# Ids ahead of tables in the load queue, each pair's last gathered unit in two halves, and two lookups' copies split by chunk

## The edit

Three edits. (1) SyncE issues the ids of lookup `u - 2` before table `u` for tables 8 to 11, and the dense features of chunk 0 and the indices of pair 1 after all of these; they were ahead of table 8. (2) The last unit of each pair is gathered with both rows of the first 128 batches first, on semaphores of its own; it is transposed in two steps into the same columns of two PSUM banks (`q14`, then `p`), and copied in two copies; the products of the second chunk wait for the first half in step 0 and for the second in step 4. (3) In the second pair the copies of lookups 2 and 3 are split into one copy for each chunk (`u`, then `v`); the first is made while the products of the other chunk still run.

```diff
--- before.py
+++ after.py
@@ -66,16 +66,16 @@
 FIRST = ("i0 a0 b0 i1 s1 l0 c0 i2 s2 l1 c1 i3 s3 l2 c2 i4 s4 r0 l3 c3 i5 s5 r1 l4 c4 s6 i6 r2 l5 c5 s7 i7 r3 l6 c6 s8 i8 "
          "r4 l7 c7 s9 i9 r5 f l8 c8 s10 i10 r6 l9 c9 s11 i11 l10 c10 r8 j0 l11 c11 r9 e0 e1 e2 e3 r10 j1 "
          "e4 e5 g j2 e6 e7 r11 j3 j4 j5")
-SECOND = ("l0 l1 q12 l2 q13 l3 q14 d0 d1 d2 d3 d4 d5 d6 c2 d7 c3 r0 o0 c0 o1 c1 o2 r1 o3 r2 o4 i6 "
+SECOND = ("l0 l1 q12 l2 q13 l3 q14 d0 p d1 d2 u2 d3 d4 u3 d5 d6 v2 d7 v3 r0 o0 c0 o1 c1 o2 r1 o3 r2 o4 i6 "
           "l4 c4 r3 i7 l5 c5 r4 i8 l6 c6 r5 l7 c7 i9 l8 c8 r6 i10 f l9 c9 r7 l10 c10 r8 "
           "j0 m0 g m1 e0 e1 e2 e3 r9 e4 e5 e6 e7 r10 m2 j1 m3 j2 r11 m4 j3 r12 j4 j5")
-THIRD = ("l0 l1 q13 o0 q14 o1 d0 d1 d2 d3 d4 d5 d6 c0 d7 c1 r0 o2 o3 r1 o4 r2 "
+THIRD = ("l0 l1 q13 o0 q14 p o1 d0 d1 d2 d3 d4 d5 d6 c0 d7 c1 r0 o2 o3 r1 o4 r2 "
          "l2 c2 r3 i6 l3 c3 i7 l4 c4 r4 i8 l5 c5 r5 l6 c6 i9 r6 l7 c7 i10 f l8 c8 r7 l9 c9 r8 l10 c10 r9 "
          "j0 m0 g m1 e0 e1 r10 e2 e3 e4 e5 e6 e7 r11 m2 j1 r12 m3 j2 j3 m4 r13 j4 j5")
-LAST = ("l0 l1 q14 o0 o1 r0 d0 d1 d2 d3 d4 d5 d6 c0 d7 c1 r1 o2 o3 r2 o4 r3 "
+LAST = ("l0 l1 q14 p o0 o1 r0 d0 d1 d2 d3 d4 d5 d6 c0 d7 c1 r1 o2 o3 r2 o4 r3 "
         "l2 c2 l3 c3 r4 i6 l4 c4 r5 i7 l5 c5 i8 r6 l6 c6 i9 r7 f l7 c7 i10 l8 c8 r8 l9 c9 r9 g l10 c10 r10 "
         "m0 m1 e0 e1 e2 e3 r11 e4 e5 e6 e7 r12")
-TAIL = "k2 q13 k3 q14 d0 d1 d2 d3 d4 d5 d6 d7 k4 o0 o1 o2 o3 o4 m0 m1 m2 m3 m4"
+TAIL = "k2 q13 k3 q14 d0 p d1 d2 d3 d4 d5 d6 d7 k4 o0 o1 o2 o3 o4 m0 m1 m2 m3 m4"
 ORDER = [FIRST, SECOND, THIRD, LAST, TAIL]
 WEIGHT_DMAS = ZC + 6
 DMA = 16
@@ -195,9 +195,14 @@
         w1_summed = sem("w1_summed")
         onehot_made = sem("onehot_made")
         onehot_read = sem("onehot_read")
+
+        half_rows = [sem(f"half_rows{t}") for t in range(TILES)]
+        first_half_turned = sem("first_half_turned")
+        first_half_out = sem("first_half_out")
         transposed = sem("transposed")
         transposed_out = sem("transposed_out")
         looked_up_out = sem("looked_up_out")
+        first_looked_up_out = sem("first_looked_up_out")
         dots_done = sem("dots_done")
         dots_out_act = sem("dots_out_act")
         dots_out_dve = sem("dots_out_dve")
@@ -329,13 +334,13 @@
                 load_table(u)
             for u in range(IDSLOTS, RAWS):
                 load_table(u)
+            for u in range(RAWS, NO + 1):
+                load_ids(u - RAWS + IDSLOTS)
+                load_table(u)
+            for u in range(NO + 1 - RAWS + IDSLOTS, NO + 1):
+                load_ids(u)
             load_dense(0)
             load_idx(1)
-            for u in range(RAWS, NO + 1):
-                load_table(u)
-                load_ids(u - RAWS + IDSLOTS)
-            for u in range(NO + 1 - RAWS + IDSLOTS, NO + 1):
-                load_ids(u)
             load_dense(1)
             for u in range(3):
                 load_ids(looked(1) + u)
@@ -388,6 +393,14 @@
                     pool.wait_ge(idx_loaded[j % 2], DMA * (j // 2 + 1))
                 if i >= RING:
                     pool.wait_ge(transposed, i - RING + 1)
+                if u == UNITS - 1:
+                    for t, k in itertools.product(range(TILES), range(2)):
+                        x = (2 * u + k) * TILES + t
+                        nc.gpsimd.indirect_dma_start(
+                            rows[:, i % RING, k, t, :], None, tables[UNIT[ALONE - 1][k]],
+                            bass.IndirectOffsetOnAxis(ap=idx_sb[:, j % 2, x:x + 1], axis=0),
+                        ).then_inc(half_rows[t], DMA)
+                    continue
                 for k in range(2):
                     f = ODD if u == ALONE else UNIT[u % (ALONE + 1)][k]
                     for t in range(TILES):
@@ -422,8 +435,19 @@
 
             def transposed_to_feat(j, u):
                 i = unit_no(j, u)
+                if u == UNITS - 1:
+                    act.wait_ge(first_half_turned, j + 1)
+                    nc.scalar.activation(unit_view(u)[:, :, 0:P], tr_ps[:, i % 2, :, 0:P], ACT.Copy
+                                         ).then_inc(first_half_out, 1)
+                    return
                 act.wait_ge(transposed, i + 1)
                 nc.scalar.activation(unit_view(u), tr_ps[:, i % 2], ACT.Copy).then_inc(transposed_out, 1)
+
+            def second_half_to_feat(j):
+                i = unit_no(j, UNITS - 1)
+                act.wait_ge(transposed, i + 1)
+                nc.scalar.activation(unit_view(UNITS - 1)[:, :, P:CH], tr_ps[:, (i + 1) % 2, :, P:CH], ACT.Copy
+                                     ).then_inc(transposed_out, 1)
 
             def looked_up_to_feat(j, u):
                 m = looked(j) + u
@@ -433,6 +457,15 @@
                 both = feat[:, :, :, ONEHOT[u] + 1]
                 nc.scalar.activation(both, lookup_out(m).rearrange("p (c b) -> p c b", c=2), ACT.Copy
                                      ).then_inc(looked_up_out, 1)
+
+            def looked_up_half(j, u, half):
+
+                m = looked(j) + u
+                act.wait_ge(onehot_read, PARTS * (m + 1))
+                act.wait_ge(dots_done, (2 * j - 1 + half) * GUNITS)
+                cs = slice(half * CH, (half + 1) * CH)
+                nc.scalar.activation(feat[:, half, :, ONEHOT[u] + 1], lookup_out(m)[:, cs], ACT.Copy
+                                     ).then_inc(looked_up_out if half else first_looked_up_out, 1)
 
             def dots_to_sbuf(n, v):
                 act.wait_ge(dots_done, n * GUNITS + v + 1)
@@ -465,10 +498,14 @@
                         split_hi(x)
                     if kind == "c":
                         looked_up_to_feat(j, x)
+                    if kind in "uv":
+                        looked_up_half(j, x, "uv".index(kind))
                     if kind == "r":
                         transposed_to_feat(j, x)
                     if kind == "q":
                         transposed_to_feat(j - 1, x)
+                    if kind == "p":
+                        second_half_to_feat(j - 1)
                     if kind == "f":
                         dense_to_feat(n)
                     if kind == "g":
@@ -557,17 +594,40 @@
 
         @block.tensor
         def _(pe):
+            def turn(j, u, bank, k, t):
+                i = unit_no(j, u)
+                return nc.tensor.transpose(tr_ps[:, bank, k, t * P:(t + 1) * P], rows[:, i % RING, k, t, :], ident[:])
+
             def transposes(j, u):
                 i = unit_no(j, u)
-                pe.wait_ge(rows_loaded[i % RING], DMA * TILES * 2 * (i // RING + 1))
+                if u == UNITS - 1:
+                    pe.wait_ge(half_rows[0], 2 * DMA * (j + 1))
+                else:
+
+                    ahead = sum(unit_no(h, UNITS - 1) % RING == i % RING for h in range(j))
+                    pe.wait_ge(rows_loaded[i % RING], DMA * TILES * 2 * (i // RING + 1 - ahead))
                 if i == 0:
                     pe.wait_ge(ident_made, 1)
                 if i >= 2:
-                    pe.wait_ge(transposed_out, i - 1)
+
+                    pe.wait_ge(transposed_out, i - (u > 0))
+                if u == UNITS - 1:
+                    for k in range(2):
+                        last = turn(j, u, i % 2, k, 0)
+                    last.then_inc(first_half_turned, 1)
+                    return
                 for k in range(2):
                     for t in range(TILES):
-                        last = nc.tensor.transpose(tr_ps[:, i % 2, k, t * P:(t + 1) * P], rows[:, i % RING, k, t, :],
-                                                   ident[:])
+                        last = turn(j, u, i % 2, k, t)
+                last.then_inc(transposed, 1)
+
+            def second_half(j):
+
+                i = unit_no(j, UNITS - 1)
+                pe.wait_ge(half_rows[1], 2 * DMA * (j + 1))
+                pe.wait_ge(transposed_out, i)
+                for k in range(2):
+                    last = turn(j, UNITS - 1, (i + 1) % 2, k, 1)
                 last.then_inc(transposed, 1)
 
             def lookup(j, u):
@@ -597,9 +657,17 @@
                     last.then_inc(onehot_read, 1)
 
             def dot_products(n, v):
+                if n % 2 and v == 0:
+                    pe.wait_ge(transposed_out, unit_no(n // 2, UNITS - 1))
+                    pe.wait_ge(first_half_out, n // 2 + 1)
+                if n % 2 and v == GUNITS // TILES:
+                    pe.wait_ge(transposed_out, unit_no(n // 2, UNITS))
+                if n % 2 == 0 and v == 0:
+                    pe.wait_ge(transposed_out, unit_no(n // 2, ALONE + has_odd(n // 2)))
                 if v == 0:
-                    pe.wait_ge(transposed_out, unit_no(n // 2, UNITS if n % 2 else ALONE + has_odd(n // 2)))
                     pe.wait_ge(looked_up_out, looked(n // 2 + 1))
+                    if n // 2 == 1:
+                        pe.wait_ge(first_looked_up_out, len(EXTRA))
                     pe.wait_ge(dense_out, n + 1)
```

(3 more changed lines are left out.)

## The computation

```python
e = jnp.stack([tbl_0[ids[:, 0]], ..., tbl_25[ids[:, 25]]], axis=1)          # (2048, 26, 128)
sd = jnp.einsum('bfd,bd->bf', e, r_dense_features)
ss = jnp.einsum('bfd,bgd->bfg', e, e)
pairs = ss[:, iu, ju]                                    # 325 pairs with f < g
h = jnp.concatenate([r_dense_features, sd, pairs, r_dense_features], axis=1)   # (2048, 607)
h = jnp.maximum(h @ W_top1 + b_top1, 0.0)                # 512
h = jnp.maximum(h @ W_top2 + b_top2, 0.0)                # 256
y = h @ W_top3                                           # (2048, 1)
```

## Where the time went without the edit

| | before |
|---|---|
| time, median of 3 runs | 357.22 us |
| the profiled execution: its time, its span | 358.96 us, 357.1 us |
| TensorE matmuls busy | 342.4 us (96%) |
| ScalarE busy | 205.9 us (58%) |
| VectorE busy | 207.0 us (58%) |
| GpSimd busy | 239.0 us (67%) |
| share of the chain of waits: TensorE, DMA, ScalarE, VectorE | 87%, 7%, 2%, 2% |
| granted clock of TensorE, 32 to 36, 36 to 40, 40 to 44, 44 to 48 us | 1.00, 0.52, 0.62, 1.00 |
| DMA engines' busy share, 4 to 40 us | 0.91 to 1.04 |

### One profiled run, no edit

The page is one execution under the profiler, slowest core; times in us unless marked ns, Lnnn a source line. Parts: engine busy times, 40 slices in busy tenths (PEclk is TensorE's granted clock), DMA queues, the critical chain, the costliest instruction groups (busy, mean ns, idle before and its releaser), DMA issues.

```text
span 357.1 us, 8384 instructions
## 1 busy us (share of the span) xinstructions
PE 342.4 (96%) x3412; PEld 290.9 (81%) x3412; DVE 207.0 (58%) x522; ACT 205.9 (58%) x268; POOL 239.0 (67%) x242
## 2 busy tenths in 40 slices
PE   8897899999899999999999999999999999998996
PEld 7575687788778888888988888898988888888885
DVE  4895899677504884716428784527327777235111
ACT  4674698762583657663565555772672675575111
POOL 5777777777777777777777777777777777700000
PEclk9999699999999999999999999999999999999999
DMA  7999829545246215263255224254246221223410
GB/s 192 237 232 229 216 54 285 146 104 148 56 116 197 54 45 156 56 147 107 59 131 168 63 61 143 54 120 137 54 101 185 73 62 50 53 58 98 97 40 2
DMA packets 46488, 40.94 MB, mean 115 GB/s; under 512 B 29059, under 2 KB 40443, under 8 KB 46451
## 3 DMA queue, kind: packets, MB, share of 16 engines
q1 hardware_dynamic: 38755, 24.81, 26.8%
q0 software_dynamic: 7552, 15.48, 17.2%
q10 hardware_dynamic: 144, 0.13, 0.1%
HBM read 34.64 MB, written 5.76 MB: 113 GB/s over the span
## 4 chain that ended last, share of the span: by engine, by line
PE 87%; DMA 7%; ACT 2%; DVE 2%; issue 1%; SPq 1%; ACTq 0%; DVEq 0%
PE oh_ps L593 39%; PE mlp_ps L632 16%; PE dot_ps L611 16%; PE mlp_ps L641 8%; PE tr_ps L569 7%; DMA ids_bc<-ids_t_dram 6%; PE mlp_ps L593 2%; DMA dots<-tbl_dram 2%; ACT feat L426 1%; DVE onehot L505 1%; ACT feat L434 0%; ACT ids_bc L417 0%; ACT table_hi L412 0%; DVE table_lo L496 0%; SPq L286 0%
## 5 line engine op out<-in xcount | busy, mean ns | idle before, releaser
L395 POOL DMA_INDIRECT rows<-tbl_dram,idx_sb x236 | 238.5, 1010 | 73.6 <-issue 70.7
L505 DVE TENSOR_SCALAR onehot<-ids_bc 125x512 fp32r<-125x512 int16 x360 | 142.9, 443 | 37.0 <-PE oh_ps L593 16.6
L593 PE MATMUL oh_ps<-onehot,table_hi 125*128 125x512 f32 x344 | 112.1, 408 | 5.4 <-DVE onehot L505 5.4
L593 PE MATMUL oh_ps<-onehot,table_lo 125*128 125x512 f32 x344 | 107.8, 395 | 0.0
L426 ACT ACTIVATE feat<-tr_ps 128x512 f32<-128x512 f32 x59 | 72.8, 1234 | 31.4 <-PE tr_ps L569 30.8
L434 ACT ACTIVATE feat<-oh_ps 128x512 f32<-128x512 f32 x43 | 52.4, 1219 | 55.2 <-PE oh_ps L593 54.5
L593 PEld LDWEIGHTS oh_ps<-onehot,table_hi 125*128 125x128 f32 x344 | 62.0, 192 | 20.4 <-issue 9.9
L593 PEld LDWEIGHTS oh_ps<-onehot,table_lo 125*128 125x128 f32 x344 | 65.5, 190 | 14.5
L611 PE MATMUL dot_ps<-feat 128*54 128x52 f32 x2048 | 57.9, 214 | 3.9 <-ACT feat L426 2.5
L611 PEld LDWEIGHTS dot_ps<-feat 128*54 128x54 f32 x2048 | 54.6, 130 | 8.6 <-issue 3.5
L514 DVE COPY dots<-dot_ps 54x416 f32<-54x416 f32 x56 | 33.3, 594 | 36.4 <-PE dot_ps L611 28.3
(11 more groups left out here) (32 smaller groups left out, 98.3 us busy)
## 6 DMA issues: line engine op xcount, KB each, us to landing
ids_bc<-ids_t_dram SPq DMA_DIRECT2D x44, 128.0 KB, 3.4
dots_scratch<-dots SPq DMA_DIRECT2D x28, 175.5 KB
rows<-tbl_dram,idx_sb POOLq DMA_INDIRECT x236
dots<-tbl_dram SPq DMA_DIRECT2D x5, 480.0 KB
w_sb<-tbl_dram SPq DMA_DIRECT2D x3, 480.0 KB
zt<-dots_scratch SPq DMA_DIRECT2D x12, 117.0 KB
dense_sb<-dense_f_dram SPq DMA_DIRECT2D x8, 128.0 KB, 3.1
zt<-tbl_dram SPq DMA_DIRECT2D x2, 480.0 KB
```

The source lines that it names most:

```text
L395: nc.gpsimd.indirect_dma_start(rows[:, i % RING, k, t, :], None, tables[f], bass.IndirectOffsetOnAxis(ap=idx_sb[:, j % 2, x:x + 1], axis=0 ...
L505: last = nc.vector.tensor_scalar(onehot_part(m, part)[:, c, :], ids_bc[0:TP, m % IDSLOTS, :], float(part * PROWS + c), None, ALU.is_equal)
L593: last = nc.tensor.matmul(lookup_out(m), table[0:TP, u, row * D:(row + 1) * D], onehot_part(m, part)[:, c, :], start=(table is table_hi an ...
```

## Measured

New time over old: 0.9883, so faster.

The changed kernel takes 353.48 us (median of 4 runs, 353.08 to 354.13), the kernel before 357.59 us beside it (4 runs, 357.12 to 358.61). The ratio is 0.9883, 95% interval 0.9855 to 0.9911: faster by 1.2%, or 4.1 us. A second set of runs gave 353.71 against 357.20, a ratio of 0.9903 (0.9865 to 0.9942). Runs more than 1.5% above the fastest of the same kernel stay out of the ratios; there were three, of the kernel before (360.00 to 361.63 us).

What follows compares the result with a forecast made beforehand. The prediction took TensorE to bound the kernel nearly throughout. Its terms, 6.7 + 1.0 + 0.4 - 0.5 - 0.3, summed to a gain of 7.3 us, giving 349.9 us, range 348.2 to 353.0.

Steps and rivals of the forecast that it cites:

- the early term: Near the start, before lookup 6: hole of 4.06 us shrinks to some 0.3, slow clock's 2.96 us goes; gain 6.7 us.
- the 0.5 us for splitting: Across the kernel: splitting transposes and copies costs about 0.5 us in all.
- The middle term: Second pair: half a copy saves about 0.5 us before the products at 91.42, split lookup copies 0.4 before 100.30.
- The tail term: In the tail: half a copy saves about 0.5 us; 0.3 taken off for GpSimd's last gather, ending unchanged at 313.26.
- the half copy in the tail: In the tail: TensorE waits for half a copy instead of a whole one, saving about 0.5 us.
- The strongest way to the other side: Dense features land near 49, lookup 10 starts late, a new hole gives back 6.7 us: 359.2 us; chance of slower 0.02.

## Looking back

### Why the prediction was right in its direction and too large in its size

**Main cause of the gain.** The hole near the start is gone, and the halves keep most of that gain past the last gathers. The ids of lookup 6 had stood behind a table of 500 KB, the dense features and an index block in one queue; TensorE stood idle for them, then ran that lookup at a lower granted clock. From the transposes before that lookup to those behind it TensorE took 11.11 us before and 5.04 after. Six more traces bear it out: with the old order the stretch took 10.33 (the kernel before again) and 7.96 us (only the halves and split copies changed), with the new order 4.15 (the whole change again), 4.20 (the order alone), and 4.49 and 5.58 with one unit's gathers left out of the whole change and of the order alone. The new order by itself shows no gain in time (ratio 0.9994), the halves and split copies by themselves 0.4% (0.9962), both together 1.0 to 1.2% (0.9903 and 0.9883).

**The sum.** I forecast a gain of 7.3 us, to 349.9; the medians gave 4.1, to 353.48, just outside my range of 348.2 to 353.0. The spans of the two profiled executions differ by 5.5 us. So of the 3.2 us between the gains 1.8 lie in the sum: 1.2 in the early term, 0.1 in the second pair and 0.6 in the tail, less 0.15 that was won in between (the 0.5 us for splitting shared evenly between second pair and tail). The other 1.4 lie in what it was subtracted from.

**The step that failed first: a hole read off one execution and subtracted from a median.** The profiled execution of the kernel before took 358.96 us, 1.37 more than its median of 357.59, and the table of the time before already showed that beside the earlier median of 357.22. Its hole was the longest of three traces with the old order: 4.06 us, against 3.14 and 2.03. A gain worked out from it (4.06 + 2.96 - 0.3 = 6.7 us) belongs to a time of 358.96. Taken from that, the forecast gain would have given 351.7, and the span's real gain of 5.5 us gives 353.5. How much of the 1.37 us is the hole is not shown: the second trace of the kernel before had a span 1.0 us shorter and this stretch 0.8 us shorter, but its execution, at 357.95 us, was itself 1.0 above its median, and no median execution was traced.

**The early term was also too large in itself.** The first products started 5.48 us earlier, not 6.7. Behind the hole I had set 6.61 against 3.65 us, but the row of 3.65 begins at 44.25, 0.24 us after that lookup's first matmul at 44.01; from start to start the two lookups took 6.45 and 3.72, so the slow clock cost 2.7 us and not 2.96. The ids could be used 3.6 us earlier, not 4.2; a rate taken from only two landings was too rough. The hole was 0.36 us, and the forecast of 0.3 met it by luck: ids at 31.2 and 1.5 us for shift and one-hot would have left none before the end of the transposes at 33.14. They came at 31.79 and took 1.81. Then lookup 6 took 4.08 us (33.60 to 37.68) against 3.72, because VectorE, held by the same ids, fed it part by part. After that TensorE stood idle for 0.28 us in front of the transposes at 42.27, waiting for gathered rows: the gather issued at 34.58 took 7.65 us to land while the DMA engines were 94% busy over the first 40 us, against a median of 3.3 over the kernel.

```profile
34.58 7.65 DMA rows<-tbl_dram,idx_sb
```

Because it was earlier, TensorE now asked for rows that had been there in time before; such waits, of 0.2 to 1.3 us, stand in this part of four of the five traces with the new order. The Trainium skill's page "DMA: Bandwidth & Descriptors", section "Queues, rings and completion order", says that each DMA engine takes turns between the queues that have work, and works each queue's own list in order. By that rule ids wait behind the tables of their own queue, and a gather gets only a share beside them; the trace agrees with both (20.6 us for 128 KB before, 7.65 us for a gather now), though no run here isolates the rule.

**The middle term was right.** Waits of 1.27 and 0.84 us became 0.81 and 0.45 in the second pair. The products began 1.20 us after the unit's transposes instead of 1.88 and then took 0.54 us longer with the second transposes among them; the split copies gave 0.39. The lead grew from 5.48 to 6.00 us; I had about 0.65.

**The tail term had the right mechanism and was too small.** I had taken the last gather as fixed, ending at 313.26 us, and the half unit as wanted near 313.3, and charged 0.3 us. The last gather in fact started at 313.64, ended at 314.58 and landed at 317.36, 3.72 us after its start; the landing I had left out of the sum. The lead fell from 6.15 to 5.49 us there. With one unit's gathers left out of the whole change the waits for rows disappeared and the products ended 0.54 us sooner, at 323.54. I had also booked 0.5 us for the half copy in the tail, and that was wrong: where rows are there in time, the stretch from the last unit's transposes to the end of the products took 8.98, 8.99 and 9.17 us in the three traces with a whole unit, and 8.95, 8.95 and 9.16 in the three with halves. In the tail the halves earn nothing on TensorE itself; they pay only by letting the products begin before the last rows land. An estimate for the profiled execution: a whole unit, transposed at 317.40 and with 8.98 us behind it, would have ended its products at 326.4, 2.3 us after the 324.08 measured. In the second trace of the whole change the rows came in time, with the last gather started at 312.52 and TensorE 1.4 us later in the tail, so there the halves had nothing to win.

**What the halves are for shows in the parts.** With the new load order alone TensorE waited 1.69 us for the last rows and 1.27 for their copy, and the kernel took 355.87 us, ratio 0.9994 (0.9961 to 1.0028). With one unit's four gathers left out of it, it took 353.51 us, ratio 0.9904 (0.9864 to 0.9944), beside 353.71 for the whole change on the same chip. So the early gain is real and GpSimd's end took it away; the halves win it back. The halves and split copies alone gave 0.9962 (0.9936 to 0.9988).

**The strongest way to the other side**, a new hole because the dense features come last in the queue, did not occur, but it was close: they landed at 45.3 us, 13.4 us after their issue at 31.91, where I had feared about 49, and ScalarE copied them at 45.59 without a wait. The 359.2 us given for that way cannot be added up from the terms of the forecast.

**What stays open.** The new order alone ranged from 353.63 to 357.60 us. A late end of GpSimd would explain the long ones, but I have no trace of such a run. Its wait for rows was 1.7 us, and its median lies 2.4 us above that with four gathers less, taken on another chip; the rest is not explained. Nor is it known how much of the 1.4 us of the halves and split copies alone is relief from late gathers: their own trace shows only the half microsecond of the second pair and no wait for rows.

### What to carry to other kernels

Subtract a hole from the time of the execution in which it was read, not from a median, and look for a second trace where the hole hangs on a DMA landing. Read the length of a stretch from start to start: rows that overlap, or begin late, add up to too much. When a chain is moved earlier by some microseconds, list every engine with its own end that was just early enough, here GpSimd's gathers, and count to where their data land, not to where they are issued. In one load queue, small loads that a consumer needs first go in front of large ones that are needed later.

### What the runs showed of the hardware

- A lookup behind a hole of 4.06 or 3.14 us ran its matmul pairs at 1.05 us instead of 0.62 and took 6.5 us to the next transposes; behind a hole of 2.03 us it took 5.33, with fewer slow pairs, and behind one of 2.06 us at the second lookup (the whole change again) four of eight pairs ran at 1.03 to 1.05 us. Before the hole TensorE had been busy without a break at the full clock (2.4 GHz), and after it the granted clock of 0.52 was close to the lower level (1.2 GHz). Behind holes of 1.88 us (with one unit's gathers left out of the whole change), 1.48 us (the changed kernel, at 12 us) and 0.36 us the matmul pairs ran at 0.70 and 0.62 us, at a granted clock of 1.00.
- One indirect gather of 64 KB occupied GpSimd for 0.94 us in the changed kernel while VectorE was lightly busy (32% in 246 to 262 us), and mostly 1.03 to 1.17 us while it made one-hot matrices (81% in 264 to 286 us); 0.30 us lay between one and the next that waited for nothing. The Trainium skill's page "SBUF — State Buffer", section "SBUF: two separate sides", names a port pair that VectorE and GpSimd share, and says that GpSimd's descriptor writing is locked out while VectorE runs certain operations. The trace agrees in direction; what each VectorE operation costs was not measured. If so, GpSimd's end depends on VectorE's work, and its last gather started between 312.32 and 314.33 us in the six traces with all 59 units.
